# Two score matmuls, then two maximum matmuls: the order of TensorE's work in an attention stage

## The chip, the cores and the metric

One core of one Trainium2 chip. The metric is the time of one execution on the device in microseconds (us), taken as the median of the runs.

## The reference, cut to what matters

The program is two blocks of a "metaformer" on a batch of 8 images of 128 channels and 32x32 = 1024 positions, float32. Each block is a token mixer and a mixture of 8 experts with 2 chosen per token. The change lies in the mixer of the first block, an attention with 8 heads of 16 channels:

```python
q = (q * scale).reshape(b * N_HEADS, ch, t)
k = (k * scale).reshape(b * N_HEADS, ch, t)
v = v.reshape(b * N_HEADS, ch, t)
weight = jnp.einsum('bct,bcs->bts', q, k)
weight = jax.nn.softmax(weight.astype(jnp.float32), axis=-1).astype(q.dtype)
a = jnp.einsum('bts,bcs->bct', weight, v).reshape(b, c, t)
out = jnp.einsum('oc,bct->bot', proj_w, xf + a) + proj_b[None, :, None]
```

The softmax subtracts the maximum of each row of scores, so the kernel computes every score twice: once to take the row maxima, once (with the maxima folded in) for the exponentials.

## The kernel before, in words

The program runs in stages with a barrier between them: load the weights; normalize and project q, k, v; attend and route to the experts (`attend_and_route_first`); the experts; the second block in four further stages. Only `attend_and_route_first` is touched.

**How the stage is tiled.** q and k of one image lie stacked in `qs` and `ks` (two copies, one per parity of the image): heads go in pairs, `u = 0` on partitions 0 to 49 and `u = 1` on partitions 64 to 113, so a matmul of one head uses only the upper or only the lower half of TensorE's rows. There are three kinds of matmul in the inner part, called S, M and W here:

- M, a maximum matmul (`take_max`, L554): scores of 128 queries against 512 keys of one head, 48 rows, into one of the three PSUM banks 5, 6 and 7. VectorE reduces the bank to one maximum per query (`reduce`, L785, called R). 128 M per image.
- S, a scores matmul (`body`, L654): scores of 128 keys against 512 queries, 50 rows (two carry the negated maxima). A pair of heads fills banks 0 and 1 or banks 2 and 3, and ScalarE takes the exponential of both banks at once (L730, 64 per image, into one of four slots of `P`).
- W, a weighing (`weigh`, L636): exponentials times v for four heads of 32 columns each, all into bank 4; eight records per step.

**The loops.** `over_images` unrolls `first()`, then `body` for each of the 8 images, then `last()`. A `body` has 32 steps. A step holds four S (two pairs), the units that `STEP_OF` gives it, and the four heads' W of the step before.

**What sets the order of the work.** A unit is one bank of the ring 5, 6, 7: an M, or one of seven other things (`proj`, `turn`, `logits`, `ranks` of the image before, `rows` with the transposed maxima). `BODY_UNITS` is a list written by rule: the maxima 80 to 127 of this image, then the maxima 0 to 79 of the next, with the others inserted. `STEP_OF` spreads its groups (two maxima or one other unit) evenly over the 32 steps. Ahead of the first image, `first()` takes the 80 first maxima of image 0 (`FIRST_UNITS`) with nothing beside them. The engines are held together by counting semaphores: TensorE adds to `unit_filled`, VectorE waits for it, reduces and adds to `unit_freed`; TensorE waits for `unit_freed` to be two behind the unit's index before it fills a bank again. `scores_ready` and `probs_ready` do the same between TensorE and ScalarE for S, and `pv_done` marks W. The last image has no maxima of a next one: its body has 48 M, all in the first 13 steps.

**Lines that the change and the prediction touch.** `maximum` (L337) turns the number of a maximum into pair, chunk, half and `u`; before, `u = 1 - k % 2`. In `body` (L641) the units of a step are dealt out one after each S, and what is over after the last:

```python
turn_of = 2 * pair + u
for index, (kind, k) in now[turn_of:turn_of + 1] if turn_of < 3 else now[3:]:
    slot = 5 + index % 3
    pe.wait_ge(unit_freed, base + max(index - 2, 0))
```

The sums of the exponentials' denominators are shuffled on VectorE four times per image (`sums`, L882), in the steps 1, 9, 17 and 25.

Of the kernel before, what the change touches and what calls it, by code (L numbers as in the profile page):

```python
# [20 lines left out]
TC = T // C  # L21
# [308 lines left out]
LEAD, MAXIMA = 80, 2 * HEADS * TC  # L330
# [5 lines left out]

def maximum(k):  # L337

    pair, c, half, u = k // 32, k // 4 % TC, k // 2 % 2, 1 - k % 2
    return pair, c, half, u  # L340


def of_next(unit):
# [3 lines left out]
def units_of(prev, more):  # L347

    return [unit for unit in BODY_UNITS if (more or not of_next(unit)) and (prev or unit[0] in ("max", "rows"))]
# [10 lines left out]
def attend_and_route_first(nc, sb, sem, bank, w, X, XF, stacks0, parts_dram, v_dram, xd_dram, table, resident, to_fold, down):  # L360
# [16 lines left out]
    unit_filled, unit_freed, negated, rows_split = sem("unit_filled"), sem("unit_freed"), sem("negated"), sem("rows_split")  # L377
    scores_ready, probs_ready, pv_done = sem("scores_ready"), sem("probs_ready"), sem("pv_done")
# [16 lines left out]
    base, tiles, ends, pad = (sb(n, [C, E], F32) for n in ("base", "tiles", "ends", "pad"))  # L395
# [24 lines left out]
    def chunk(b, q):  # L420
        return X[:, b * T + q * C:b * T + (q + 1) * C]

    def flat(t):
        return t[:].rearrange("t q e -> t (q e)")
# [19 lines left out]
    def units_at(e, units):  # L444


        return [(index, unit) for index, unit in enumerate(units) if STEP_OF[unit] == e]

    with nc.Block() as block:
# [93 lines left out]
        def _(pe):  # L543
            def rows(b, g, slot):
                pe.wait_ge(negated, b * 2 + g + 1)
                pe.transpose(bank[0:32, slot, 0:C], nm[:, 32 * g:32 * g + 32], w["ident"]).then_inc(unit_filled, 1)

            def take_max(b, par, k, slot):

                pair, c, half, u = maximum(k)  # L550
                rows = slice(u * ROWS, u * ROWS + KB)
                if k % 64 == 0:
                    pe.wait_ge(qk_loaded[k // 64], b * LOADS)
                pe.matmul(bank[:, slot, :], qs[par][rows, pair, c * C:(c + 1) * C].bitcast(F32R),  # L554
                          ks[par][rows, pair, half * HALF:(half + 1) * HALF].bitcast(F32R), start=True, stop=True).then_inc(unit_filled, 1)

            def project(b, n, slot):

                if n == 0:
                    pe.wait_ge(a_ready, b * 4 + 4)  # L560
                pe.matmul(bank[:, slot, :], w["wproj"], XF[:, bass.ds(b * T + n * HALF, HALF)], start=True, stop=False)
                for g in range(2):
                    ins = pe.matmul(bank[:, slot, :], w["wproj_heads"][:, g * C:(g + 1) * C],
                                    a[:, g, n * HALF:(n + 1) * HALF], start=False, stop=(g == 1))
                ins.then_inc(unit_filled, 1)
# [29 lines left out]
            def first():  # L595
                pe.matmul(bank[:, 3, 0:E], w["centre"], w["moe0_router"], start=True, stop=True).then_inc(centred_router, 1)
                for index, (kind, k) in enumerate(FIRST_UNITS):
                    if index >= 3:
                        pe.wait_ge(unit_freed, index - 2)
                    if kind == "max":  # L600
                        take_max(0, 0, k, 5 + index % 3)
                    else:
                        rows(0, 0, 5 + index % 3)
                pe.wait_ge(router_ready, 1)

            def turn(b, n, slot):
                pe.wait_ge(X_added, 2 * b + 2)
                for u in range(4):
                    ins = pe.transpose(bank[:, slot, u * C:(u + 1) * C], chunk(b, 4 * n + u), w["ident"])
                ins.then_inc(unit_filled, 1)  # L610

            def logits(b, slot):
                pe.wait_ge(router_ready, 1)
                for q in range(G):
                    ins = pe.matmul(bank[:, slot, q * E:(q + 1) * E], chunk(b, q), router[:], start=True, stop=True)
                ins.then_inc(unit_filled, 1)

            def ranks(b, slot):
                pe.wait_ge(mask_ready, b + 1)
                pe.matmul(bank[:, slot, 0:(G + 1) * E], w.before, flat(mask), start=True, stop=False)  # L620
                for d in range(1, G + 1):
                    ins = pe.matmul(bank[:, slot, d * E:(G + 1) * E], w.ones, mask[:, 0:G + 1 - d, :].rearrange("t q e -> t (q e)"),
                                    start=False, stop=(d == G))
                ins.then_inc(unit_filled, 1)

            def weigh(b, par, e):

                g, n, s = e // 16, e // 8 % 2, e % 8
                pe.wait_ge(probs_ready, b * 2 * STEPS + 2 * e + 2)
                if e == 0:  # L630
                    pe.wait_ge(v_loaded, (b + 1) * 16)
                if s == 0:
                    pe.wait_ge(o_copied, b * 4 + 2 * g + n)
                for j in range(4):
                    head = 4 * g + j
                    ins = pe.matmul(bank[32 * j:32 * j + 32, 4, :], vt[:, par, s, head * VH:(head + 1) * VH],  # L636
                                    P[:, (2 * e + j // 2) % SLOTS, j % 2 * HALF:(j % 2 + 1) * HALF],
                                    start=(s == 0), stop=(s == 7))
                ins.then_inc(pv_done, 1)

            def body(b, before, par, base, prev, more):  # L641
                units = units_of(prev, more)
                for e in range(STEPS):
                    g, n, s = e // 16, e // 8 % 2, e % 8
                    now = units_at(e, units)
                    for pair in range(2):
                        x = 2 * e + pair
                        if e % 16 == 0 and pair == 0:
                            pe.wait_ge(rows_loaded, (2 * b + g + 1) * SHIFTS)

                        pe.wait_ge(probs_ready, b * 2 * STEPS + (x - 1 if prev else max(x - 1, 0)))
                        for u in range(2):
                            rows_of = slice(u * ROWS, u * ROWS + KM)
                            ins = pe.matmul(bank[:, 2 * pair + u, :], ks[par][rows_of, 2 * g + pair, s * C:(s + 1) * C].bitcast(F32R),  # L654
                                            qs[par][rows_of, 2 * g + pair, n * HALF:(n + 1) * HALF].bitcast(F32R), start=True, stop=True)
                            if u == 1:
                                ins.then_inc(scores_ready, 1)
                            turn_of = 2 * pair + u
                            for index, (kind, k) in now[turn_of:turn_of + 1] if turn_of < 3 else now[3:]:
                                slot = 5 + index % 3  # L660
                                pe.wait_ge(unit_freed, base + max(index - 2, 0))
                                if kind == "max":
                                    take_max(*((b + 1, 1 - par) if k < LEAD else (b, par)), k, slot)
                                elif kind == "rows":
                                    rows(b if k else b + 1, k, slot)
                                elif kind == "proj":
                                    project(before, k, slot)
                                elif kind == "turn":
                                    turn(before, k, slot)
                                elif kind == "logits":  # L670
                                    logits(before, slot)
                                else:
                                    ranks(before, slot)
                    if e:
                        weigh(b, par, e - 1)
                    elif prev:
                        weigh(before, 1 - par, STEPS - 1)

            def last():
# [16 lines left out]
                for e in range(2, E):  # L696
# [3 lines left out]
                    sum_bias(e)  # L700

            over_images(pe, first, body, last)

        @block.scalar
# [1766 lines left out]
```

## Time and profile before

| what | us |
|---|---|
| median of the runs (3 runs, 2305.85 to 2318.96) | 2318.91 |
| the profiled execution | 2318.96 |
| its span, first to last instruction | 2317.1 |
| mean granted TensorE clock over the span, as a share of 2.4 GHz | 0.871 |
| TensorE busy in the span | 1979.6 (85%) |
| VectorE busy | 1415.7 (61%) |
| ScalarE busy | 1084.8 (47%) |
| GpSimd busy | 728.6 (31%) |

PE is TensorE's matmuls, PEld its weight loads, DVE is VectorE, ACT ScalarE. PEclk is the clock that TensorE was granted as a share of 2.4 GHz: it is at one of two levels, 1.00 (2.4 GHz) or 0.50 (1.2 GHz), and a number between is a mean over a stretch. The end of a matmul is modelled, and overlapping matmuls are counted once in the busy time. "L554" is line 554 of the kernel.

### The profile page before, as it was taken

How to read it: one execution, taken by the hardware profiler on the slowest of the kernel's cores; microseconds unless marked ns; L12 is line 12 of the kernel's file. 1: busy time of each engine (PE TensorE's matmuls, PEld its weight loads, DVE VectorE, ACT ScalarE, POOL GpSimd, SP SyncE). 2: the span in 40 equal slices, each digit the busy share in tenths (PEclk: the TensorE clock that was granted, in tenths of full speed). 3: DMA queues.
4: the chain of work that ended last, by engine and by line, in shares of the span. 5: the costliest groups of instructions: out<-in, count | busy, mean ns of one | idle time of the engine just before them, and what ended most of it. 6: DMA issues, size and time to landing. Idle time of an engine off the chain costs nothing. (4 is left out here: it accounts for less than half of the span.)

```text
span 2317.1 us, 40967 instructions
## 1 busy us (share of the span) xinstructions
PE 1979.6 (85%) x13306; PEld 1172.6 (51%) x13307; DVE 1415.7 (61%) x3146; ACT 1084.8 (47%) x1666; POOL 728.6 (31%) x845
## 2 busy tenths in 40 slices
PE   5869999999999999999679997998649994599994
PEld 2434343333333333333357776555436662499992
DVE  4768777878687878783326665771434666244444
ACT  4613665656565656567124443442115553244443
POOL 1120003333333333334425555000000667455551
PEclk9966896979697979798779999999979986799996
DMA  4944221223231313001333333321200142233326
GB/s 161 276 177 74 29 47 29 65 28 65 29 65 28 65 29 64 2 20 43 92 92 99 97 99 94 138 98 52 57 20 28 60 133 83 66 95 93 89 75 227
DMA packets 126334, 184.33 MB, mean 80 GB/s; under 512 B 43312, under 2 KB 87600, under 8 KB 123888
## 3 DMA queue, kind: packets, MB, share of 16 engines
q1 hardware_dynamic: 107760, 142.57, 24.3%
q0 software_dynamic: 18432, 39.88, 5.1%
q8 instruction: 87, 1.43, 0.3%
q14 instruction: 55, 0.45, 0.1%
HBM read 99.04 MB, written 73.20 MB: 74 GB/s over the span
## 5 line engine op out<-in xcount | busy, mean ns | idle before, releaser
L785 DVE TENSOR_REDUCE mx<-bank 128x1 f32<-128x512 f32 x1024 | 634.3, 684 | 115.7 <-PE bank L554 112.7
L730 ACT ACTIVATE P<-bank 128x1024 f32<-128x1024 f32 x512 | 496.5, 1021 | 372.3 <-PE bank L654 372.1
L554 PE MATMUL bank<-ks,qs 48*128 48x512 f32 x1024 | 441.8, 531 | 45.1 <-DVE mx L785 28.2
L654 PE MATMUL bank<-qs,ks 50*128 50x512 f32 x1024 | 366.0, 492 | 5.4 <-ACT P L730 5.3
L1296 POOL DMA_INDIRECT results<-yo,places x284 | 274.4, 966 | 282.4 <-DVE yo L1286 236.1
L654 PEld LDWEIGHTS bank<-qs,ks 50*128 50x128 f32 x1024 | 186.2, 215 | 308.5 <-ACT P L730 190.7
L636 PE MATMUL bank<-P,vt 128*32 128x512 f32 x2048 | 318.2, 698 | 0.8 <-ACT P L730 0.7
L554 PEld LDWEIGHTS bank<-ks,qs 48*128 48x128 f32 x1024 | 197.1, 218 | 175.9 <-DVE mx L785 175.0
L1212 PE MATMUL bank<-xt,up 128*128 128x256 f32 x1136 | 274.6, 385 | 3.2 <-DVE xt L1263 1.4
L2295 POOL DMA_INDIRECT dispatched<-planes,places x128 | 124.1, 970 | 419.7 <-DVE stats L2139 357.7
L1212 PEld LDWEIGHTS bank<-xt,up 128*128 128x128 f32 x1136 | 207.0, 192 | 30.3 <-issue 3.3
L1243 ACT ACTIVATE hidden<-bank,rec 128x256 f32<-128x256 f32 x284 | 125.4, 475 | 144.6 <-PE bank L1212 144.6
L1005 POOL TENSOR_TENSOR a<-o,den 128x512 f32<-128x512 f32 x32 | 40.7, 1272 | 429.1 <-ACT den L718 429.1
L1281 DVE TENSOR_TENSOR y<-bank,rec 128x256 f32<-128x256 f32 x142 | 60.3, 425 | 133.6 <-PE bank L1221 133.6
L1221 PE MATMUL bank<-planes,hidden 128*128 x1136 | 138.5, 275 | 0.7 <-DVE y L1281 0.7
L1055 POOL DMA_INDIRECT dispatched<-outgoing,places x128 | 123.8, 968 | 45.1 <-issue 40.6
L1221 PEld LDWEIGHTS bank<-planes,hidden 128*128 128x128 f32 x1136 | 132.5, 192 | 1.0 <-issue 0.9
L1723 PE MATMUL bank<-planes,bands 32*32 32x240 f32 (+2 forms) x3840 | 85.8, 395 | 40.8 <-issue 24.9
L1248 ACT ACTIVATE gate<-bank,rec 128x256 f32<-128x256 f32 x142 | 67.4, 475 | 110.4 <-PE bank L1212 110.3
L1744 DVE STREAM_TRANSPOSE planes<-out 128x1024 f32<-128x1024 f32 x24 | 43.7, 1892 | 97.6 <-ACT out L1736 97.6
L1195 PE MATMUL bank<-weights,xr 128*128 128x128 f32 x284 | 55.5, 278 | 47.5 <-DMA xr<-dispatched 47.5
L1723 PEld LDWEIGHTS bank<-planes,bands 32*32 32x32 f32 x3840 | 59.8, 105 | 66.6 <-issue 40.3
(294 smaller groups left out, 2517.8 us busy)
## 6 DMA issues: line engine op xcount, KB each, us to landing
xr<-dispatched SPq DMA_DIRECT2D x142, 130.0 KB
qk_parts<-parts SPq DMA_DIRECT2D x16, 1024.0 KB, 7.1
qs<-qk_parts SPq DMA_DIRECT2D x84, 128.0 KB
ks<-qk_parts SPq DMA_DIRECT2D x84, 128.0 KB
v_turned<-vt SPq DMA_DIRECT2D x8, 1024.0 KB, 5.3
vt<-v_turned SPq DMA_DIRECT2D x8, 1024.0 KB
bands<-results SPq DMA_DIRECT2D x32, 256.0 KB, 3.7
y<-results SPq DMA_DIRECT2D x32, 256.0 KB
```

Source lines behind the costliest of these rows:

```text
L554: pe.matmul(bank[:, slot, :], qs[par][rows, pair, c * C:(c + 1) * C].bitcast(F32R), ks[par][rows, pair, half * HALF:(half + 1) * HALF].bit ...
L636: ins = pe.matmul(bank[32 * j:32 * j + 32, 4, :], vt[:, par, s, head * VH:(head + 1) * VH], P[:, (2 * e + j // 2) % SLOTS, j % 2 * HALF:(j ...
L654: ins = pe.matmul(bank[:, 2 * pair + u, :], ks[par][rows_of, 2 * g + pair, s * C:(s + 1) * C].bitcast(F32R), qs[par][rows_of, 2 * g + pair ...
L730: act.activation(P[:, x % SLOTS, :], bank[:, 2 * pair:2 * pair + 2, :] .rearrange("p a t -> p (a t)"), ACT.Exp).then_inc(probs_ready, 1)
L785: dve.tensor_reduce(mx[:, row, half:half + 1], bank[:, slot, :], AX.X, ALU.max).then_inc(unit_freed, 1)
L1055: pool.indirect_dma_start(xd_dram, bass.IndirectOffsetOnAxis(places[:, q, k:k + 1], 0), outgoing[:, q, k, :], None).then_inc(sent, 16)
L1212: ins = pe.matmul(bank[:, 2 + f, 0:SLOT], up[:, p, f * C:(f + 1) * C], xt[:, p, :], start=True, stop=True)
L1221: ins = pe.matmul(bank[:, 6 + p, q * C:(q + 1) * C], hidden[:, p, f, q * C:(q + 1) * C], weights(e, W2 + f * C), start=(f == 0), stop=(f = ...
L1243: act.activation(hidden[:, p, f, :], bank[:, 2 + f, 0:SLOT], ACT.Gelu, bias=rec[:, r, f:f + 1]).then_inc(h_ready, 1)
L1296: pool.indirect_dma_start(yd_dram, bass.IndirectOffsetOnAxis(places[:, p, q:q + 1], 0), yo[:, p, q, :], None).then_inc(sent[p], 16)
L1723: ins = pe.matmul(sums[:, :, y0:y1], bands[rows, m * TAPS + dy, :], plane[:, :, y0 + dy - PAD:y1 + dy - PAD], start=(dy == DY_ORDER[0]), s ...
L2295: pool.indirect_dma_start(xd_dram, bass.IndirectOffsetOnAxis(places[:, p, q, k:k + 1], 0), rows[p][:, q, k, :], None).then_inc(sent[p], 16)
```

## The change

The u of a maximum is turned round; S and M are issued in couples; and a couple of M waits once, for two free banks, where each M waited for one. The units of a step are dealt out in two parts: after the first pair of S the first couple of M (or one other unit), after the second pair all the rest. Numbers of instructions, their sizes and all other engines' programs stay.

```diff
 def maximum(k):
 
-    pair, c, half, u = k // 32, k // 4 % TC, k // 2 % 2, 1 - k % 2
+    pair, c, half, u = k // 32, k // 4 % TC, k // 2 % 2, k % 2
     return pair, c, half, u
+
+
+def first_half(now):
+
+    return 2 if now and now[0][1][0] == "max" else 1
...
                 for index, (kind, k) in enumerate(FIRST_UNITS):
-                    if index >= 3:
-                        pe.wait_ge(unit_freed, index - 2)
+                    if kind != "max" or k % 2 == 0:
+                        needed = index + (1 if kind == "max" else 0) - 2
+                        if needed > 0:
+                            pe.wait_ge(unit_freed, needed)
...
-                            if u == 1:
-                                ins.then_inc(scores_ready, 1)
-                            turn_of = 2 * pair + u
-                            for index, (kind, k) in now[turn_of:turn_of + 1] if turn_of < 3 else now[3:]:
-                                slot = 5 + index % 3
+                        ins.then_inc(scores_ready, 1)
+                        for index, (kind, k) in now[:first_half(now)] if pair == 0 else now[first_half(now):]:
+                            slot = 5 + index % 3
+                            if kind != "max":
                                 pe.wait_ge(unit_freed, base + max(index - 2, 0))
-                                if kind == "max":
-                                    take_max(*((b + 1, 1 - par) if k < LEAD else (b, par)), k, slot)
...
+                            elif k % 2 == 0:
+                                pe.wait_ge(unit_freed, base + max(index - 1, 0))
+                            if kind == "max":
+                                take_max(*((b + 1, 1 - par) if k < LEAD else (b, par)), k, slot)
...
```

On TensorE, in image 0, a step with four units. Before (L654 is S, L554 is M, L636 is W; the names of the semaphores are those of an earlier stage that had the same numbers: `rstd_ready_44` is `unit_freed`, `group_ready_48` is `probs_ready`):

```order
L654 MATMUL bank<-qs_18,ks_19 128x512 [waits group_ready_48]
L554 MATMUL bank<-ks,qs 128x512 [waits rstd_ready_44]
L654 MATMUL bank<-qs_18,ks_19 128x512
L554 MATMUL bank<-ks,qs 128x512 [waits rstd_ready_44]
L654 MATMUL bank<-qs_18,ks_19 128x512 [waits group_ready_48]
L554 MATMUL bank<-ks,qs 128x512 [waits rstd_ready_44]
L654 MATMUL bank<-qs_18,ks_19 128x512
L554 MATMUL bank<-ks,qs 128x512 [waits rstd_ready_44]
L636 MATMUL bank<-P,vt 32x512 [waits group_ready_48]
L636 MATMUL bank<-P,vt 32x512 x3
```

The same step of the changed kernel (S is at L661 there, M at L559, W at L643):

```order
L661 MATMUL bank<-qs_18,ks_19 128x512 [waits group_ready_48]
L661 MATMUL bank<-qs_18,ks_19 128x512
L559 MATMUL bank<-ks,qs 128x512 [waits rstd_ready_44]
L559 MATMUL bank<-ks,qs 128x512
L661 MATMUL bank<-qs_18,ks_19 128x512 [waits group_ready_48]
L661 MATMUL bank<-qs_18,ks_19 128x512
L559 MATMUL bank<-ks,qs 128x512 [waits rstd_ready_44]
L559 MATMUL bank<-ks,qs 128x512
L643 MATMUL bank<-P,vt 32x512 [waits group_ready_48]
L643 MATMUL bank<-P,vt 32x512 x3
```

The first M stands behind two S in place of one; of four waits for a free bank two are left, and each asks for two banks.

On TensorE, in image 0, step 16, with six units. Before:

```order
L654 MATMUL bank<-qs_18,ks_19 128x512 [waits group_ready_48]
L554 MATMUL bank<-ks,qs 128x512 [waits rstd_ready_44]
L654 MATMUL bank<-qs_18,ks_19 128x512
L554 MATMUL bank<-ks,qs 128x512 [waits rstd_ready_44] x3
L636 MATMUL bank<-P,vt 32x512 [waits group_ready_48]
```

The changed kernel:

```order
L661 MATMUL bank<-qs_18,ks_19 128x512 [waits group_ready_48]
L661 MATMUL bank<-qs_18,ks_19 128x512
L559 MATMUL bank<-ks,qs 128x512 [waits rstd_ready_44]
L559 MATMUL bank<-ks,qs 128x512
L559 MATMUL bank<-ks,qs 128x512 [waits rstd_ready_44]
L559 MATMUL bank<-ks,qs 128x512
L643 MATMUL bank<-P,vt 32x512 [waits group_ready_48]
```

Shown is the second half of the step: the three M that stood at its end one after another, each with a wait, are now two couples behind the second pair of S.

## Rows read from the trace of the kernel before

**Rows 1.** Stretches: us, busy PE, PEld, DVE, ACT, POOL (x), PEclk, DMA share, GB/s.

```profile
150.10:199.66 49.56, 47.03 (x82) 22.24 (x82) 48.49 (x83) 0.00 (x0) 7.22 (x4) 0.50 0.13 32
538.65:658.47 119.82, 114.55 (x563) 45.88 (x559) 91.34 (x180) 69.61 (x81) 37.66 (x53) 0.83 0.26 45
658.47:774.13 115.66, 108.43 (x564) 43.30 (x560) 91.25 (x180) 69.55 (x81) 37.69 (x53) 0.90 0.25 47
1009.37:1102.60 93.23, 87.64 (x478) 31.16 (x478) 42.49 (x98) 66.73 (x80) 42.23 (x57) 0.91 0.13 39
```

**Rows 2.** Waits of images 1 to 6: who for whom, us, times, longest.

```profile
DVE mx L785 <- PE bank L554: 87.1, 136, 1.7
...
PEld bank L554 <- DVE mx L785: 123.6, 246, 2.3
```

**Rows 3.** Timeline, four-M step, full clock, PE then DVE: start, us, what.

```profile
653.05 0.50 PE L654 MATMUL bank<-qs,ks 50*128 50x512 f32 x1
...
653.39 0.63 PE L654 MATMUL bank<-qs,ks 50*128 50x512 f32 x2
653.63 0.39 PE L554 MATMUL bank<-ks,qs 48*128 48x512 f32 x1
...
654.34 0.49 PE L554 MATMUL bank<-ks,qs 48*128 48x512 f32 x1
654.76 1.06 PE L636 MATMUL bank<-P,vt 128*32 128x512 f32 x8
655.76 0.50 PE L654 MATMUL bank<-qs,ks 50*128 50x512 f32 x1
...
653.59 2.48 DVE L785 TENSOR_REDUCE mx<-bank 128x1 f32<-128x512 f32 x4 [0.23 <-PE bank L554]
```

**Rows 4.** Timeline, six-M step, full clock, PE.

```profile
671.18 0.50 PE L654 MATMUL bank<-qs,ks 50*128 50x512 f32 x1
...
672.47 1.70 PE L554 MATMUL bank<-ks,qs 48*128 48x512 f32 x3
...
675.09 0.50 PE L654 MATMUL bank<-qs,ks 50*128 50x512 f32 x1
```

**Rows 5.** Timeline, four-M step, half clock, PE then DVE.

```profile
599.36 0.79 PE L654 MATMUL bank<-qs,ks 50*128 50x512 f32 x1
...
599.96 1.05 PE L654 MATMUL bank<-qs,ks 50*128 50x512 f32 x2
...
600.81 0.62 PE L654 MATMUL bank<-qs,ks 50*128 50x512 f32 x1
600.95 0.79 PE L554 MATMUL bank<-ks,qs 48*128 48x512 f32 x1
601.67 1.93 PE L636 MATMUL bank<-P,vt 128*32 128x512 f32 x8
603.53 0.79 PE L654 MATMUL bank<-qs,ks 50*128 50x512 f32 x1
...
600.20 2.48 DVE L785 TENSOR_REDUCE mx<-bank 128x1 f32<-128x512 f32 x4 [1.69 <-PE bank L554]
```

**Rows 6.** Timeline, six-M step, half clock, PE: its first S and the next step's.

```profile
619.77 0.79 PE L654 MATMUL bank<-qs,ks 50*128 50x512 f32 x1
...
625.14 0.79 PE L654 MATMUL bank<-qs,ks 50*128 50x512 f32 x1
```

**Rows 7.** Timeline, a step of the last image without M, PE.

```profile
1088.30 0.49 PE L654 MATMUL bank<-qs,ks 50*128 50x512 f32 x2
```

**Rows 8.** Busy time by stretch: steps of image 3, columns as in rows 1.

```profile
538.65:568.00 29.35, 28.12 (x144) 10.85 (x140) 21.64 (x37) 16.50 (x20) 14.20 (x15) 1.00 0.61 119
568.20:572.90 4.70, 4.51 (x22) 1.30 (x18) 4.07 (x7) 2.57 (x3) 2.33 (x3) 0.82 0.13 43
611.16:615.61 4.45, 2.62 (x21) 1.04 (x18) 4.12 (x12) 3.33 (x6) 0.42 (x1) 1.00 1.08 136
615.61:619.77 4.16, 4.16 (x20) 1.65 (x17) 3.53 (x9) 1.94 (x2) 1.13 (x2) 0.50 1.02 130
```

More of the change, by code:

```diff
@@ L655, in body @@
                                             qs[par][rows_of, 2 * g + pair, n * HALF:(n + 1) * HALF].bitcast(F32R), start=True, stop=True)
-                            if u == 1:
-                                ins.then_inc(scores_ready, 1)
-                            turn_of = 2 * pair + u
-                            for index, (kind, k) in now[turn_of:turn_of + 1] if turn_of < 3 else now[3:]:
-                                slot = 5 + index % 3
-                                pe.wait_ge(unit_freed, base + max(index - 2, 0))
-                                if kind == "max":
-                                    take_max(*((b + 1, 1 - par) if k < LEAD else (b, par)), k, slot)
[L664 to L673, printed above, removed]
@@ new lines, in body @@
+                        ins.then_inc(scores_ready, 1)
+                        for index, (kind, k) in now[:first_half(now)] if pair == 0 else now[first_half(now):]:
+                            slot = 5 + index % 3
+                            if kind != "max":
+                                pe.wait_ge(unit_freed, base + max(index - 2, 0))
+                            elif k % 2 == 0:
+                                pe.wait_ge(unit_freed, base + max(index - 1, 0))
+                            if kind == "max":
+                                take_max(*((b + 1, 1 - par) if k < LEAD else (b, par)), k, slot)
+                            elif kind == "rows":
+                                rows(b if k else b + 1, k, slot)
+                            elif kind == "proj":
+                                project(before, k, slot)
+                            elif kind == "turn":
+                                turn(before, k, slot)
+                            elif kind == "logits":
+                                logits(before, slot)
+                            else:
+                                ranks(before, slot)
```

## The prediction

> **What bounds the kernel now.** I read busy time by image first. The change lies in the stage that attends over eight images: 49.6 us of maxima ahead of the first image, then eight bodies, of which two in the middle last 119.8 and 115.7 us and the last 93.2 [rows 1]. TensorE looks busy for 95% of a body, but its matmuls overlap. VectorE is busy 91 us of a middle body, ScalarE 70: neither is full. The waits say why [rows 2]: over images 1 to 6 VectorE sits 87.1 us until a scores-for-maximum matmul (L554, "M") has filled a bank, and the weight loads of M sit 123.6 us until VectorE's reduce (L785, "R") has freed one. Each waits for the other: the bound is a loop through both.
>
> The timeline shows that loop in a step with four M at the full clock [rows 3]. S is a scores matmul (L654), W the eight records of L636. S and M start together at 653.05. R of the first M (R0) starts at 653.59, 0.54 later. The fourth M starts at 654.34, 0.75 after R0 started, because the three banks are full until then; W follows 0.42 later, and the next S and M 1.00 after W. Sum: 0.54+0.75+0.42+1.00 = 2.71 us, the whole step. The other M and three of the S lie inside it; four reduces take 2.48.
>
> A step with six M has three M one after another, each at a reduce's pace, from 672.47 on [rows 4]: the sixth starts 1.20 after the fourth (1.70 less the 0.50 of one), and the step lasts 675.09-671.18 = 3.91. At the half clock (1.2 GHz) the four-M step is 0.84 (R0) + 0.75 + 0.72 + 1.86 = 4.17 [rows 5] and the six-M step 625.14-619.77 = 5.37 [rows 6]. A body has 32 steps: seven with six M, nineteen with four, five with two, one with none.
>
> **The change, step by step.** It changes no count of matmuls, reduces or bytes. It makes S,S,M,M,S,S,M,M of S,M,S,M,S,M,S,M, and lets each couple of M wait once, for two free banks of three. Four edits, three consequences.
>
> Pairing itself: does S beside S, or M beside M, run at once as S beside M does? Two S of the last image, which has no M left there, begin together and last 0.49 together [rows 7]; the new u = k % 2 puts two M of a couple on different row halves. So yes, and the matmuls that ran alone (the last S and last M of a step) now run in couples. That shortens TensorE's own work, but not the loop, since after R0 one M or two take the same 0.42 until W.
>
> First cost: R0 comes later. Two S now stand ahead of the first M. The second couple of a step starts 0.34 after the first (653.39) and its M last 0.39 [rows 3]. R0 then starts at 0.34+0.39+0.05 (the gap between the end of M and R) = 0.78 instead of 0.54. The couple M2,M3 waits for R0 as M3 alone did. The step is 0.78+0.75+0.42+1.00 = 2.95, +0.24. At the half clock the second couple starts 0.60 later (599.96) and lasts 0.62 [rows 5]: R0 at 1.27 instead of 0.84, the step 4.60, +0.43.
>
> Second cost: in a six-M step the third reduce has no bank ready. Its M now starts only when R0 has ended. At the full clock M2 starts at 0.78+0.75 = 1.53, R2 at 1.53+0.50+0.05 = 2.08, the last couple at 2.08+0.75 = 2.83, W at 3.26, the next step at 4.25: +0.34. At the half clock: 1.27, 2.02, 2.86, 3.61, then 0.72 and 1.86: 6.19, +0.82.
>
> Third cost, the maxima ahead of image 0: there TensorE does M alone at the half clock, and VectorE is busy 48.5 of the 49.6 us [rows 1], with 81 units at 0.61 each. Now a couple starts when the last but one reduce has ended, so from one R to the R two later is 0.75 + 0.79 + 0.05 = 1.59 instead of 1.22: 0.37 times 40 couples = 15 us. At the full clock it would be 3.
>
> What is queued behind: W, the next S and so ScalarE's exponentials all stand behind the waiting M on TensorE, as before. ScalarE (70 of 118 us) has room and gets its first S couple sooner. Steps with two or no M are paced by ScalarE or by the projections; I take 0 for them, bounded by one couple's 0.34 either way. Three steps a body start late anyway behind the shuffle of L882, where VectorE has work waiting and a later first M costs nothing. SP's queue isn't touched.
>
> Sum of the loop for a middle body. The mean clock of the two bodies, 0.83 and 0.90 [rows 1], puts 34% and 20% of their time at the half clock, about 32 us or seven steps: two with six M, four with four. Full: 5 x 0.34 + 12 x 0.24 = 4.6. Half: 2 x 0.82 + 4 x 0.43 = 3.4. Together 8 us a body, 56 for seven bodies, 3 for the last (13 of its steps have M), 15 ahead of them: 74 us.
>
> **The clock.** This is the unknown term, and the largest. A step at the half clock costs 1.65 (four M) to 1.94 us (six) more than at the full one in the new order. How many more will there be? Rows of before: from 538.65 to 568.0, six-M steps of 3.9 and one of 4.28 with the full clock held throughout [rows 8]. A step of 4.45 us, with VectorE busy on the routing and TensorE busy only 2.62, was followed by a step at 0.50 [rows 8]. In all, of the full-clock steps of 4.25 to 4.5 us without a projection (seven first steps, six of this kind) three were followed by the half clock, and of the 22 six-M steps of 3.9 none; in at least four other six-M steps the clock fell within the step, as at 568.2 [rows 8]. The new six-M step is 4.25 with less matmul time in it, and the low stretch after such a fall lasts some four steps in this trace. Ends of the term: no further step; all the other 25 of a body (42 us, 300 over the stage). I take eight more per body, two falls of four steps, nearer to the lower end since most long steps kept the clock: 8 x 1.7 = 13.6 us, 95 for seven bodies, 3 for the last.
>
> The Trainium skill ("TensorE: Matmul & The Clock Gate", section "A second HAM failure mode: psum-queue depth-cycling") says that a matmul kernel that cycles through PSUM banks and idles briefly between groups makes the clock swing between its levels; the rows at 0.83 and 0.90 agree that it already does here. By that rule the term above is present; without it the time would be the first rival's.
>
> Total: the profiled execution took 2318.96 us (span 2317.1), as good as the median of the runs, 2318.91. 2319 + 74 + 98 = 2491; I say 2490.
>
> **Rivals.** (a) The clock's share stays: 2319 + 74 = 2393. For it: the seven first steps at 4.25 to 4.28 that kept the clock. Against: five such steps in each body now, and a fuller half-clock step (4.17) that becomes 4.60 for the same work, so that the full clock may come back later. (b) The clock is low for most of the stage: with eighteen further steps a body, 7 x (8+31) + 18 = 291, so 2610. For it: ahead of image 0 and through its first steps the clock is low for 49.6 us at a stretch [rows 1], with TensorE doing M at VectorE's pace. Against: projections and two-M steps are dense and bring it back. (c) Faster: TensorE's couples decide. If M3's wait for R0 isn't what W waits for, four couples instead of three and two single ones save a 0.24 spacing in each four-M step, about 0.43 at the half clock: 7 x (12 x 0.24 + 7 x 0.43) = 41, so 2278. It decides where TensorE, not the bank, is late, that is where the fourth M would start without a pause after S. At the full clock the fourth M starts 0.71 after the third (653.63 to 654.34) where M that don't wait are 0.24 apart, which speaks against it; at the half clock it starts only 0.14 after the last S (600.81 to 600.95). The Trainium skill (same page, Part 3 "Packing small matmuls") says that matmuls on different row groups run concurrently; by that alone (c) would be the result. (d) Nothing measurable: costs and savings cancel inside 1%.
>
> **How the numbers follow.** Forecast (2440 to 2550) 0.42; (a) 0.24; (b) 0.24; (c) 0.04; (d) 0.06. A measurement of this kernel tells about 1% from no change. Slower by over 1%: the first three, 0.90; within 1%: 0.06; faster: 0.04. The range must reach (a) and (b) and leaves out (c), (d) and the far end of (b): 2375 to 2620.
>
> **What would show it.** Right: a four-M step of 2.95 and a six-M step of 4.25 us at the full clock; R0 0.78 after the step's first S; two M starting together 0.05 after R0's end; VectorE's wait for M well above 87.1 us over the six middle bodies; maxima ahead of image 0 in about 64 us; a granted clock of 0.7 to 0.8 in the bodies. Wrong: steps at 2.7 or below, M of a couple starting apart, or bodies under 118 us. If the clock stays at 0.83 to 0.90, only the second term falls, and if it drops to 0.6, that term was too small.

## The result

The changed kernel takes 2387.26 us (median of 4 runs, 2371.07 to 2409.18) against 2318.93 us. By the mean of the runs it takes 1.0285 times as long, 95% interval 1.0215 to 1.0356; this ratio leaves out the longest run, 2409.18 us, which had the lowest mean clock of the changed kernel's runs, 0.854. The forecast was slower, 2490 us, with a range of 2375 to 2620. Direction and range hold; the size does not: 68 us were added where 171 were forecast. The nearest of the forecast's cases is its first rival, 2393, though not for the reason that this rival gives (see below).

The profiled execution of the changed kernel took 2361.93 us (span 2360.0), 43 more than that of before and 25 less than the median of its own kind. Those 25 us are a matter of the clock, as shown below.

The changed kernel's stretches (us, busy time of PE, PEld, DVE, ACT, POOL, then PEclk): the maxima ahead of image 0, images 3 and 4, image 7.

```profile
148.70:212.76 64.06, 31.95 (x84) 11.84 (x83) 52.33 (x82) 0.00 (x0) 7.17 (x4) 0.50 0.14 30
...
566.72:693.15 126.43, 106.88 (x563) 37.31 (x559) 94.29 (x180) 69.63 (x80) 37.58 (x53) 0.81 0.24 43
693.15:811.86 118.71, 96.85 (x563) 34.43 (x559) 94.21 (x180) 69.48 (x80) 37.70 (x53) 0.90 0.25 46
1053.89:1143.49 89.60, 78.09 (x478) 26.56 (x478) 44.07 (x98) 66.55 (x79) 42.06 (x57) 0.96 0.13 41
```

Against [rows 1] the stretch ahead of image 0 is 14.5 us longer, image 3 by 6.6, image 4 by 3.1, and image 7 is 3.6 shorter. The granted clock of the bodies is about what it was. TensorE's busy time falls (106.9 of 114.6 us in image 3) while the body gets longer: two matmuls now run in the time of one, and the engine waits instead.

A four-M step at the full clock (timeline: start, us, instruction; L661 is S, L559 M, L643 W, L793 R), TensorE's rows and then VectorE's:

```profile
684.33 0.50 PE L661 MATMUL bank<-qs,ks 50*128 50x512 f32 x2
684.66 0.40 PE L559 MATMUL bank<-ks,qs 48*128 48x512 f32 x2
684.90 0.40 PE L661 MATMUL bank<-qs,ks 50*128 50x512 f32 x2
685.85 0.50 PE L559 MATMUL bank<-ks,qs 48*128 48x512 f32 x2 [0.54 <-DVE mx L793]
686.28 1.06 PE L643 MATMUL bank<-P,vt 128*32 128x512 f32 x8
687.27 0.50 PE L661 MATMUL bank<-qs,ks 50*128 50x512 f32 x2
```

```profile
685.10 2.57 DVE L793 TENSOR_REDUCE mx<-bank 128x1 f32<-128x512 f32 x4 [0.38 <-PE bank L559]
```

Four couples, each inside 0.40 to 0.50 us. R0 starts 0.77 after the first S, where it was 0.54 [rows 3]. The second couple of M starts 0.75 after that, W 0.43 later, the next S 0.99 later: 2.94 us instead of 2.71. The four reduces span 2.57 instead of 2.48 us: the third has to wait for its bank.

A six-M step, TensorE alone:

```profile
615.82 0.50 PE L661 MATMUL bank<-qs,ks 50*128 50x512 f32 x2
...
617.34 0.50 PE L559 MATMUL bank<-ks,qs 48*128 48x512 f32 x2 [0.56 <-DVE mx L793]
618.62 0.49 PE L559 MATMUL bank<-ks,qs 48*128 48x512 f32 x2 [0.78 <-DVE mx L793]
619.05 1.07 PE L643 MATMUL bank<-P,vt 128*32 128x512 f32 x8
620.04 0.49 PE L661 MATMUL bank<-qs,ks 50*128 50x512 f32 x2
```

4.22 us, 0.31 more than in [rows 4], with 1.28 between the last two couples where two reduces alone would give 1.20. At the half clock (four-M, against [rows 5]):

```profile
572.33 0.79 PE L661 MATMUL bank<-qs,ks 50*128 50x512 f32 x2
572.92 0.63 PE L559 MATMUL bank<-ks,qs 48*128 48x512 f32 x2
...
574.33 0.80 PE L559 MATMUL bank<-ks,qs 48*128 48x512 f32 x2 [0.35 <-DVE mx L793]
575.06 1.94 PE L643 MATMUL bank<-P,vt 128*32 128x512 f32 x8
576.92 0.79 PE L661 MATMUL bank<-qs,ks 50*128 50x512 f32 x2
```

4.59 us instead of 4.17. The waits over images 1 to 6 (us in total, times, longest) grew on both sides of the loop:

```profile
PEld bank L559 <- DVE mx L793: 221.3, 204, 2.6
PE bank L559 <- DVE mx L793: 128.8, 198, 2.2
...
DVE mx L793 <- PE bank L559: 112.2, 184, 1.7
```

VectorE waited 87.1 us for M before and waits 112.2 now; the weight loads of M waited 123.6 and wait 221.3 [rows 2].

What the forecast had not seen are the steps with projections, transposes and the like: they became shorter. Step 10 of image 3 has two times four transposes (`turn`) and no M. In the changed kernel:

```profile
608.80 0.51 PE L661 MATMUL bank<-qs,ks 50*128 50x512 f32 x2
609.24 0.65 PE L616 MATMUL bank<-weights,X 128*128 128x128 f32 x4
609.83 0.50 PE L661 MATMUL bank<-qs,ks 50*128 50x512 f32 x2
...
611.84 0.50 PE L661 MATMUL bank<-qs,ks 50*128 50x512 f32 x2
```

The same step in the order of before, in experiment e8 (S is L678 there):

```profile
615.01 0.49 PE L678 MATMUL bank<-qs,ks 50*128 50x512 f32 x1
...
616.02 0.50 PE L678 MATMUL bank<-qs,ks 50*128 50x512 f32 x1
...
617.04 0.50 PE L678 MATMUL bank<-qs,ks 50*128 50x512 f32 x2
...
618.47 0.49 PE L678 MATMUL bank<-qs,ks 50*128 50x512 f32 x1
```

The four S take three places there, two of them with one S alone, and two places now: 3.04 us instead of 3.46. The table has the medians over images 1 to 6 of the time from a step's first S to the next step's; the kernels with the order of before are the kernel before and the second experiment, those with the changed order are the changed kernel and the experiments e5 and e9.

| step | clock | before | changed |
|---|---|---|---|
| four M (14 a body) | full | 2.71 | 2.94 |
| four M behind the shuffle (2, 26) | full | 3.02 | 3.10 |
| six M (4, 8, 16, 24) | full | 3.91 | 4.22 |
| six M (0) | full | 4.26 | 4.44 |
| four M | half | 4.17 | 4.59 |
| six M | half | 5.37 | 6.17 |
| projection (6) | full | 5.09 | 4.67 |
| projection (7) | full | 5.10 | 4.86 |
| transposes (10) | full | 3.46 | 3.03 |
| ranks (22) | full | 2.65 | 2.42 |
| maxima's rows (13) | half | 4.49 | 4.06 |

### The profile page after: what moved, and what is told of

Same layout as the page of the kernel before. It is cut to its first block and busy times, and to the rows that moved or that the text cites. A ratio compares the mean times of both kernels' runs of the same rounds, so it can differ in the third digit from the quotient of the medians.

```text
span 2360.0 us, 40967 instructions
## 1 busy us (share of the span) xinstructions
PE 1877.7 (80%) x13306; PEld 1093.6 (46%) x13307; DVE 1441.9 (61%) x3146; ACT 1084.6 (46%) x1666; POOL 728.8 (31%) x845
## 5 line engine op out<-in xcount | busy, mean ns | idle before, releaser
L793 DVE TENSOR_REDUCE mx<-bank 128x1 f32<-128x512 f32 x1024 | 658.5, 687 | 153.1 <-PE bank L559 149.7
L559 PE MATMUL bank<-ks,qs 48*128 48x512 f32 x1024 | 269.5, 523 | 188.0 <-DVE mx L793 187.9
L643 PE MATMUL bank<-P,vt 128*32 128x512 f32 x2048 | 315.2, 691 | 0.9 <-ACT P L738 0.7
L661 PE MATMUL bank<-qs,ks 50*128 50x512 f32 x1024 | 261.4, 509 | 4.9 <-ACT P L738 4.9
L559 PEld LDWEIGHTS bank<-ks,qs 48*128 48x128 f32 x1024 | 111.7, 215 | 321.3 <-DVE mx L793 321.3
L661 PEld LDWEIGHTS bank<-qs,ks 50*128 50x128 f32 x1024 | 108.8, 210 | 283.6 <-issue 144.3
L1283 DVE SCALAR_TENSOR_TENSOR hidden<-bank,rec,gate 128x256 f32<-128x256 f32 x142 | 68.7, 484 | 43.2 <-ACT gate L1256 33.3
```

Of the source, the lines that this page charges most:

```text
L793: dve.tensor_reduce(mx[:, row, half:half + 1], bank[:, slot, :], AX.X, ALU.max).then_inc(unit_freed, 1)
```

## The experiments

All ratios are against the kernel before, run again beside the experiments (2307.67 us for e1, e2, e3 and e7; 2312.14 for e4, e5, e8 and e9). How much of an execution ran at the half clock is explained, with a table, at e9.

**e1: the new order, each M waiting for its own bank.** In the changed kernel:

```diff
-                            if kind != "max":
-                                pe.wait_ge(unit_freed, base + max(index - 2, 0))
-                            elif k % 2 == 0:
-                                pe.wait_ge(unit_freed, base + max(index - 1, 0))
+                            pe.wait_ge(unit_freed, base + max(index - 2, 0))
```

and in `first()` the wait of before.

> Order S,S,M,M of the changed kernel, but each maximum matmul M waits for its own bank only (as before). Theory A (the loop: S,S ahead of the first M makes R0 start 0.78 us after the step's first S; the joint wait costs only the third reduce and the maxima ahead of image 0): four-M steps stay 2.94 us, six-M steps 4.15 at the full and 5.8 at the half clock, the maxima ahead of image 0 return to 49.5 us; the profiled time about 20 us above before, if the low-clock time is alike. Theory B (the joint wait makes the whole cost): four-M steps 2.71, six-M steps 3.90, time at or below that of before.

Measured: 2344.11 us, ratio 1.0184 (1.0132 to 1.0236). Four-M steps 2.94 and 4.59 us, six-M steps 4.13 and 5.78, the stretch ahead of image 0 49.0. The profiled execution is 20.6 us of span above that of before, as expected; the medians are 36 apart. A six-M step of its timeline:

```profile
562.75 0.50 PE L659 MATMUL bank<-qs,ks 50*128 50x512 f32 x2
563.09 0.40 PE L559 MATMUL bank<-ks,qs 48*128 48x512 f32 x2
...
563.56 0.39 PE L559 MATMUL bank<-ks,qs 48*128 48x512 f32 x1
564.27 1.69 PE L559 MATMUL bank<-ks,qs 48*128 48x512 f32 x3 [0.32 <-DVE mx L788]
...
566.89 0.50 PE L659 MATMUL bank<-qs,ks 50*128 50x512 f32 x2
```

The third M no longer waits, and the step is 0.09 shorter than in the changed kernel, but still 0.23 longer than before. Theory B falls: the joint wait is not what lengthens the four-M steps. It costs 0.09 us in a six-M step at the full clock and 0.39 at the half.

**e2: the joint wait ahead of image 0 alone.** In the kernel before:

```diff
-                    if index >= 3:
-                        pe.wait_ge(unit_freed, index - 2)
+                    if kind != "max" or k % 2 == 0:
+                        needed = index + (1 if kind == "max" else 0) - 2
+                        if needed > 0:
+                            pe.wait_ge(unit_freed, needed)
```

> The kernel before, with the joint wait of a couple of M only in the maxima ahead of image 0. Theory A: that stretch takes 64 us instead of 49.5 and the bodies are unchanged, time before + 14 to 15 us (2333). Theory B (the stretch has slack, or its low clock is lifted): 49.5 us, time as before.

Measured: 2336.14 us, ratio 1.0124 (1.0088 to 1.0159). The stretch and image 0 after it:

```profile
149.10:213.20 64.10, 32.01 (x83) 11.82 (x82) 52.32 (x82) 0.00 (x0) 7.17 (x4) 0.50 0.14 30
213.20:316.70 103.50, 97.87 (x509) 37.98 (x506) 82.89 (x140) 66.92 (x73) 5.26 (x7) 0.86 0.31 49
```

14.5 us more in the stretch and the same 103.5 in image 0, as Theory A has it. The medians are 28 apart, though, and the spans of the profiled executions 20: more than the 14.5 of the stretch. By the table at e9 the executions of e2 have 39 us more at the half clock than those of before, the 14.5 of the stretch among them; the rest of the difference goes with these.

**e3: the first couple of M ahead of the first S.**

```diff
+                    cut = first_half(now)
+                    if cut == 2:
+                        issue(now[:2])
                     for pair in range(2):
...
                         ins.then_inc(scores_ready, 1)
...
+                        if pair:
+                            issue(now[cut:])
+                        elif cut == 1:
+                            issue(now[:1])
```

(`issue` is the inner loop of before over units, each with its own wait.)

> Couples as in the changed kernel, but in a step that begins with maxima the first couple of M stands ahead of the first S (M,M,S,S,S,S,M,M), each M waiting for its own bank. Theory A: R0 is back at 0.54 us after the step's start, four-M steps 2.71 and six-M steps 3.90 us, while the steps with projections, transposes and logits keep the changed kernel's lengths (4.67, 4.87, 3.04, 3.98), some 2 us less per body than before: about 2300, faster than before. Theory B (couples as such are slower, or a late S starves ScalarE): four-M steps above 2.85, time 2340 or more.

Measured: 2276.16 us, ratio 0.9844 (0.9796 to 0.9893): below before, by 1 to 2%, and 24 us below the 2300 expected. A four-M step, TensorE and then VectorE (M is L559, S L679):

```profile
623.02 0.50 PE L559 MATMUL bank<-ks,qs 48*128 48x512 f32 x2
623.36 0.63 PE L679 MATMUL bank<-qs,ks 50*128 50x512 f32 x4
623.82 0.97 PE L559 MATMUL bank<-ks,qs 48*128 48x512 f32 x2
624.73 1.07 PE L641 MATMUL bank<-P,vt 128*32 128x512 f32 x8
625.72 0.50 PE L559 MATMUL bank<-ks,qs 48*128 48x512 f32 x2
```

```profile
623.55 2.48 DVE L797 TENSOR_REDUCE mx<-bank 128x1 f32<-128x512 f32 x4 [0.63 <-PE bank L559]
```

R0 is back at 0.53 and the step at 2.70 us. Couples are not slower in themselves; what counts is what stands ahead of the first M. Theory B falls. The executions of e3 have 66 us less at the half clock than those of before (e9), which the expectation had left out.

**e4: u turned round, nothing else.** In the kernel before:

```diff
-    pair, c, half, u = k // 32, k // 4 % TC, k // 2 % 2, 1 - k % 2
+    pair, c, half, u = k // 32, k // 4 % TC, k // 2 % 2, k % 2
```

> The kernel before with u = k % 2 alone, so that the first S and the first M of a step use the same half of TensorE's rows. Theory A (what counts is when the first M starts): S0 runs alone, the first M starts one place (0.34 us) later beside the second S, R0 at 0.78, and four-M steps take 2.94 us at the full clock and 4.6 at the half, as in the changed kernel; about before + 35 us or more. Theory B (neighbours on different halves are needed throughout, else all run singly): four-M steps above 3.3 us, before + 100 us. Theory C (the halves don't matter): 2.71.

Measured: 2371.07 us, ratio 1.0292 (1.0202 to 1.0382). A four-M step:

```profile
679.41 0.50 PE L654 MATMUL bank<-qs,ks 50*128 50x512 f32 x2
679.74 0.40 PE L554 MATMUL bank<-ks,qs 48*128 48x512 f32 x2
...
680.92 0.50 PE L554 MATMUL bank<-ks,qs 48*128 48x512 f32 x1 [0.32 <-DVE mx L785]
681.35 1.06 PE L636 MATMUL bank<-P,vt 128*32 128x512 f32 x8
682.34 0.51 PE L654 MATMUL bank<-qs,ks 50*128 50x512 f32 x2
```

Alone, the turned u gives the changed kernel's four-M step: the first M starts 0.33 after the first S and the step is 2.93. The order in the program is that of before, S,M,S,M, but it is not the order in which the matmuls start. Theory A had the first S run alone; instead the second S, which stands behind the first M in the program, starts with the first S at 679.41, and the first M, which needs the half that the first S holds, starts at 679.74. This is so in every step with four M. So e4 starts its matmuls in the changed kernel's order up to the third M, and has its step; e1 shows that this holds without the joint wait, and e3, with the same couples and the first M ahead, has the old step. That settles what lengthens the four-M steps.

**e5: the changed kernel with single waits ahead of image 0.**

```diff
-                    if kind != "max" or k % 2 == 0:
-                        needed = index + (1 if kind == "max" else 0) - 2
-                        if needed > 0:
-                            pe.wait_ge(unit_freed, needed)
+                    if index >= 3:
+                        pe.wait_ge(unit_freed, index - 2)
```

> The changed kernel with the maxima ahead of image 0 waiting singly as before. Theory A: that stretch 49.5 us instead of 64.1, bodies as in the changed kernel (four-M 2.94, six-M 4.22): 14 to 15 us below the changed kernel at the same low-clock time, about before + 50 by medians. Rival: the bodies react (another start against the clock's changes) and the difference is lost in the low-clock time.

Measured: 2377.95 us, ratio 1.0312 (1.0214 to 1.041). The stretch takes 49.0 us and the bodies 931.2 in all (930.7 in the changed kernel), yet the median is only 5 us below e9's, and the four executions lie between 2345.38 and 2394.14. By medians the 14.5 us can't be told from the swing of the clock, and the rival holds in so far.

**e7: couples only in steps of fewer than four units** (6, 7, 10, 11, 13, 22), the rest as before, each unit with its own wait:

```diff
+                    coupled = len(now) < 4
+                    cut = 2 if now and now[0][1][0] == "max" else 1
...
+                            if not coupled:
+                                issue(now[turn_of:turn_of + 1] if turn_of < 3 else now[3:])
+                            elif turn_of == 1:
+                                issue(now[:cut])
+                            elif turn_of == 3:
+                                issue(now[cut:])
```

> The kernel before, with the couples S,S / M,M only in steps of fewer than four units (steps 6, 7, 10, 11, 13 and 22 of 32); the other steps as before. Theory A: four-M and six-M steps 2.71 and 3.90; the six sparse steps as in the changed kernel, about 2 us less per body, and a clock that falls less often after step 11: 2290 to 2305. Theory B (the sparse steps gained only because their neighbours were slower): time as before.

Measured: 2264.85 us, ratio 0.9821 (0.9776 to 0.9865): the fastest of all, below the 2290 to 2305 expected. Three dense steps in a row (four, six and four M) are as before. The whole of the eight bodies takes 850.6 us at a mean clock of 0.93, where the kernel before takes 902.9 and the changed one 930.7:

```profile
197.10:1047.70 850.60, 795.47 (x4335) 311.77 (x4337) 672.86 (x1311) 551.55 (x632) 258.56 (x366) 0.93 0.25 46
...
533.09:535.81 2.72, 2.62 (x21) 1.04 (x17) 2.49 (x5) 2.69 (x4) 1.55 (x2) 1.00 1.05 145
535.81:539.72 3.91, 3.62 (x24) 1.40 (x20) 3.68 (x7) 1.99 (x3) 3.00 (x4) 1.00 1.05 160
539.72:542.43 2.71, 2.61 (x21) 1.03 (x18) 2.48 (x5) 1.89 (x2) 2.10 (x3) 1.00 0.94 358
```

The eight bodies of the kernel before:

```profile
199.66:1102.60 902.94, 854.66 (x4335) 336.71 (x4337) 672.93 (x1311) 551.01 (x632) 258.21 (x366) 0.87 0.24 43
```

The sparse steps measure 4.67, 4.87, 3.03 and 2.42, as in the changed kernel. They are worth 1.8 us a body by themselves, some 13 in all; the rest of the 43 us goes with a clock that is low for less time, 472 us of an execution on average instead of 568 (e9).

**e8: the opposite, couples with joint waits in steps of four and more units and ahead of image 0,** the sparse steps in the order of before (`coupled = len(now) >= 4`).

> The changed kernel's couples and joint waits in steps of four or more units and ahead of image 0; the six sparse steps a body in the order of before. Theory A (the clock term of the prediction was hidden by the sparse steps): the dense steps as in the changed kernel (2.94, 4.22), the sparse ones as before (5.09, 5.10, 3.46), and time at the low clock well above both kernels' 227 to 242 us within the bodies, so 2410 or more. Theory B (the clock term is simply small): the sum of the loop alone, 2319 + 74, about 2390, with low-clock time of 240 us or less.

Measured: 2404.66 us, ratio 1.0447 (1.0347 to 1.0547). Its bodies, and those of the changed kernel in its two profiles (the first one's and e9's), each in one row:

```profile
213.10:1172.40 959.30, 805.05 (x4336) 282.77 (x4336) 694.43 (x1311) 550.26 (x632) 258.20 (x366) 0.86 0.22 40
```

```profile
212.76:1143.49 930.73, 769.34 (x4336) 268.21 (x4336) 695.02 (x1311) 551.16 (x632) 258.06 (x366) 0.88 0.23 42
```

```profile
212.60:1172.30 959.70, 802.47 (x4336) 277.99 (x4336) 694.88 (x1311) 552.31 (x632) 258.40 (x366) 0.84 0.21 40
```

Between the two theories. It is 22 us above e9, of which 13 are the sparse steps' own 1.8 us times seven. The low clock in its bodies, 274 us, is inside what the changed kernel itself shows (227 and 307). So the sparse steps hid a part of the cost, but no term of the size that the forecast had.

**e9: the changed kernel again.**

> The changed kernel again, to tie its time to its granted clock over several executions. Theory A: executions differ only by the time at the half clock: the mean clock and the time go together, some 0.3 to 0.4 us of time per us at the half clock. Rival: they differ by something else, and time doesn't follow the clock.

Measured: 2382.74 us, ratio 1.0283 (1.0203 to 1.0362), and a profiled execution of 2393.1 us of span where the first profile had 2360.0: 33 us between two executions of one program. The rows above show where: the bodies take 959.7 instead of 930.7 us, at a mean clock of 0.84 instead of 0.88, with all step lengths at either clock the same. Theory A holds.

Every execution lists its span and mean clock; 2 x (1 - clock) x span is its time at the half clock. The rows have every execution of a kernel; the 13 of before are those run beside the experiments:

| kernel (executions) | mean span | mean us at the half clock | from, to |
|---|---|---|---|
| before (13) | 2308.6 | 568 | 524, 627 |
| changed (9: first profile and runs, e9) | 2380.5 | 651 | 595, 703 |
| e1 (4) | 2345.0 | 606 | 561, 646 |
| e2 (4) | 2334.5 | 607 | 588, 622 |
| e3 (4) | 2271.7 | 502 | 452, 524 |
| e4 (4) | 2372.5 | 654 | 619, 713 |
| e5 (4) | 2372.0 | 652 | 572, 718 |
| e7 (4) | 2263.1 | 472 | 451, 485 |
| e8 (4) | 2407.1 | 698 | 645, 769 |

A straight line through the nine executions of the changed kernel rises by 0.40 us of span per us at the half clock, one through the 13 of before by 0.26; for the kernels with four executions it is 0.15 (e2, over a narrow range) to 0.37. So what the clock is worth is known only roughly. Of the 83 us more at the half clock (651 against 568), 14.5 are the longer stretch ahead of image 0, which runs at the half clock from end to end. The other 68 go with 18 us (at 0.26) to 27 us (at 0.40). The 72 us between the mean spans are then 14.5 for that stretch, 18 to 27 for the clock, and 30 to 40 for longer steps.

The same table crosses two things: the order of the dense steps and that of the sparse ones. With both as before it is 568 us at the half clock, with the dense steps lengthened and the sparse ones shortened (changed) 651, with the dense steps lengthened and the sparse ones left as before (e8) 698 (in both, 14.5 of it is the longer stretch ahead of image 0), with only the sparse steps shortened (e7) 472. Longer steps of either kind go with more time at the half clock.

## Why the prediction was right and wrong

**The loop as the bound: right.** R0 started 0.77 us after the first S (forecast 0.78), the four-M step took 2.94 and 4.59 us (2.95, 4.60), the six-M step 4.22 and 6.17 (4.25, 6.19), the stretch ahead of image 0 64.1 (64). e1, e3 and e4 show the mechanism: the place of the first M sets the four-M step, whether or not the M are coupled and however they wait.

**The joint wait: right in kind.** e1 takes it away and gets back 0.09 (full clock) and 0.39 us (half) per six-M step; e2 puts it ahead of image 0 alone and adds 14.5 us there (forecast 15).

**"Steps with two or no M ...; I take 0 for them": wrong.** The sum for dense steps was 8 us a body. Measured at the full clock it is 5.8 (six-M steps 2.1, four-M steps 3.7), and with the two six-M and four four-M steps at the half clock of the forecast's own mix, 2 x 0.49 + 4 x 0.19 more, 7.5. The sparse steps give back 0.42, 0.24, 0.43, 0.23, 0.24 and 0.23 (steps 6, 7, 10, 11, 13, 22 at the full clock; for 11 and 13 from e8 and the changed kernel, 4.21 to 3.98 and 2.54 to 2.30), 1.8 us a body. An S with a `turn` behind it ran alone, and a couple takes no longer than one S (0.43 us to what follows, in both kernels' step 10). The rival (c) had named this saving, but looked for it in the steps where the bank, not TensorE, is late. The forecast's bound of one couple's 0.34 does not hold either: two of the six steps save more than that each (0.42, 0.43), and the six together 1.8. With this, 15 ahead of image 0 and some 5.5 for each of six middle bodies, the loop's cost is 50 us or less instead of 74. The profiled executions show 14.5 + 27.8 = 42, with 15 us less at the half clock in the bodies (227 against 242), worth 4 to 6 us; the executions at large give 14.5 and 30 to 40, or 45 to 54 (e9).

**"I take eight more [low steps] per body": wrong in size, and the step that failed most.** It would have been some 270 us more at the half clock, 98 us of time. Measured over whole executions, without the stretch ahead of image 0, it is 68 us more, which go with 18 to 27 us of time: some 10 us a body, about two steps where eight were forecast. Within the bodies of single profiles there are 227 and 307 us at the half clock (e5: 227) against 242 and 244 (before, e2), so that one profile can't show it at all. The clock's falls in the profiles tell more. Before and in e2 it fell 20 and 22 times in the bodies; in the changed kernel, e9 and e5 24, 30 and 27 times. Long steps did lose the clock: it fell in the first step of five or six of seven bodies, against none and one. But in step 11, with the routing's small matmuls, it had fallen in all seven bodies of both profiles of before, and falls in three of seven now. And a low stretch lasts 242/20 = 12 us before, under three steps, and 8 to 10 us now, not the four steps of some 18 us of the forecast; the 12 us stood in the trace of before. The count of falls is no measure by itself: in e4 and e8, which have long dense steps too, the clock fell only 15 and 18 times, and stayed low for 18 and 15 us each. The runs agree on the direction: e8, with the slow order in all dense and in all sparse steps, has the most half-clock time (698 us) and e7, with neither, the least (472). They show no size that could have been read off beforehand.

In the Trainium skill's "TensorE: Matmul & The Clock Gate" ("A second HAM failure mode: psum-queue depth-cycling") the swing comes from brief idling of TensorE between groups of matmuls. The amount of idling does not order these kernels. In the bodies TensorE's records leave 48 us free before and 55 in e7, which has the shorter time at the half clock (472 against 568); and e4, whose bodies follow in one row, leaves only 67 us free where the changed kernel leaves 161, with as much time at the half clock (654 and 651).

```profile
199.56:1144.90 945.34, 878.74 (x4336) 336.97 (x4339) 674.34 (x1312) 551.12 (x632) 257.77 (x366) 0.86 0.22 41
```

What exactly makes the clock fall at one step of 4.2 us and not at the next was not separated by an experiment and stays open.

**The rivals.** (a) put 2393 on an unchanged clock share and is nearest in time, but by luck, since two errors cancel: its loop term was too large by the sparse steps, and the share of time at the half clock did rise (568 of 2309 us to 651 of 2381 us). (c) was refuted in the dense steps and came true in the sparse ones. (b) and (d) didn't happen. "A granted clock of 0.7 to 0.8 in the bodies" was wrong; by body it is 0.81 to 0.96 in the first profile, and in e9's only one body, image 0 with 0.71, is below 0.8.

## What to carry to other kernels

In this kernel two engines wait for each other through a small ring of banks, and what decides the length of a step is how early the first filling of a round starts, not how densely the filling engine works. Where a kernel has such a loop, try first to pair up what has no one waiting for it and to put ahead what the other engine waits for. The same edit was a loss in steps bound by the ring and a gain in the others, so apply it by kind of step: e7 did, without the joint waits, and took 1.8% less than before (1.4 to 2.2) where the edit everywhere took 2.9% more. And add up the cheap steps of a loop, not only the full ones: a saving of 0.2 to 0.4 us in six of 32 steps was a quarter of the loop's cost.

## What the runs showed of the hardware

The stretch ahead of image 0, with nothing but M on TensorE, ran at a clock of 0.50 from end to end in every kernel, for 49 to 64 us, although TensorE's records fill 47.0 of its 49.6 us in the kernel before [rows 1]. The clock alone moves executions of one program: nine of the changed kernel lie between 2360.0 and 2407.3 us of span, and between 0.874 and 0.854 in mean clock. The places where it falls shift too: with 14.5 us more ahead of all bodies and the same instructions in them (e2), it fell four times in step 21 and twice in step 4, where before it fell once in each.

The order in which matmuls stand in the program is not always the order in which they start. In e4 a matmul on the free half of the rows started 0.33 us ahead of one that stands before it and needs the half in use, in all 138 steps of four M.

A matmul of half the rows that has no partner takes as long as a couple: in step 10 a single S or a couple has 0.43 to 0.44 us until the transposes behind it start. From the last couple of M to W there are 0.43 us at the full clock, from couple to couple 0.24; the Trainium skill ("TensorEngine Tiling (Array Packing)", "Key Properties") says that a change of the tiling mode drains the array, and these rows agree in that the way to W, which uses all rows, is the longer one. No run separates the drain from the rest of that time.
